# A new order of the time steps on the partitions, the last staging split over two engines, and the last store over two queues, in a one-core early-fusion block

## The edit

Three things change. First, partition 64 tp + b of tile j now holds step 4 tp + j of the group: the four tiles of a partition are neighbouring steps. The host orders patches and indices so; transposes whose result must stay in order of time write two runs of 64 columns through `in_time_order`; the copies of `parts`, `seen`, the gate and the output between DRAM and SBUF become, for each partition, one run over the four tiles; `store_parts` is two transfers instead of one, with its counts doubled. Second, in the last stage ScalarE stages feature half 0 and GpSimd half 1, each with its own semaphore. Third, SyncE issues the output store of partitions 0 to 63, and ScalarE that of partitions 64 to 127, two groups after the group was staged.

```diff
--- before.py
+++ after.py
@@ -30,7 +30,7 @@
 
 EPS_LN = 1e-5
 PRIMED = 1
-PARTS_AHEAD = 16
+PARTS_AHEAD = 32
 
 
 def early_fusion_kernel(nc, patches, wtok, idx, embs, wtxt, w_in, w_proj, b_beta, w_out,
@@ -110,11 +110,14 @@
         gate = sb(whole, "gate", [P, 2, NT, P])
         sq_in = [sem(f"sq_in{u}") for u in range(2)]
 
+        def in_time_order(bank, j):
+            return bank.rearrange("p (tp j b) -> p j tp b", tp=2, j=NT)[:, j]
+
         def load_gated(sp, g, u):
             for tp in range(2):
                 for dst, src in ((sq, sq_d), (gate, gate_d)):
-                    sp.dma_start(dst[B * tp:B * tp + B, u],
-                                 src[:, ds(g * TG + 1, TG), :].rearrange("b (j tp) f -> tp b j f", tp=2)[tp]
+                    sp.dma_start(dst[B * tp:B * tp + B, u].rearrange("p j f -> p (j f)"),
+                                 src[:, ds(g * TG + (1 + NT * tp), NT), :].rearrange("b j f -> b (j f)")
                                  ).then_inc(sq_in[u], 16)
 
         scan = whole.enter_context(ExitStack())
@@ -217,7 +220,7 @@
             kqT_stored = [primed[f"kqT_stored{u}"] for u in range(2)]
             compacted = sem("compacted")
             parts_step, parts_ready = sem("parts_step"), sem("parts_ready")
-            PARTS_STORES = 16
+            PARTS_STORES = 32
             ksq_ready, kss_ready, beta_in_ready = sem("ksq_ready"), primed["kss_ready"], sem("beta_in_ready")
             opb_ready = primed["opb_ready"]
             opb_stored = [primed[f"opb_stored{u}"] for u in range(2)]
@@ -229,7 +232,7 @@
                 sp.wait_ge(opb_ready, n + 1 + PRIMED)
                 for j in range(NT):
                     for tp in range(2):
-                        sp.dma_start(kvb_d[:, ds(n * TG + (2 * j + tp), 1)].rearrange("q o s f -> q (o s) f"),
+                        sp.dma_start(kvb_d[:, ds(n * TG + (NT * tp + j), 1)].rearrange("q o s f -> q (o s) f"),
                                      opb[B * tp:B * tp + B, u, j, 0:3 * P]).then_inc(opb_stored[u], 16)
 
             def store_columns(sp, n, u):
@@ -241,8 +244,10 @@
 
             def store_parts(sp, n, u):
                 sp.wait_ge(parts_ready, n + 2)
-                sp.dma_start(parts_d[ds(n * TG, TG)].rearrange("(j tp) b q f -> (tp b) j (q f)", tp=2),
-                             parts[:, u].rearrange("p j q f -> p j (q f)")).then_inc(parts_stored[u], 16)
+                for tp in range(2):
+                    sp.dma_start(parts_d[ds(n * TG + NT * tp, NT)].rearrange("j b q f -> b j (q f)"),
+                                 parts[B * tp:B * tp + B, u].rearrange("p j q f -> p j (q f)")).then_inc(
+                                     parts_stored[u], 16)
 
             def compact(sp, n, u):
                 sp.wait_ge(opb_stored[u], (n - u) * (STORES // 2) + STORES + PRIMED)
@@ -655,8 +660,8 @@
                         pe.wait_ge(p2_read_act, n + 1 + PRIMED)
                         pe.wait_ge(kn_ready, n + 1 + PRIMED)
                         for j in range(NT):
-                            nc.tensor.transpose(ps[:, 4, j * P:(j + 1) * P], opb[:, u % 2, j, KO:KO + P], ident[:])
-                            mm = nc.tensor.transpose(ps[0:NS, 5, j * P:(j + 1) * P], opb[:, u % 2, j, QO:QO + NS],
+                            nc.tensor.transpose(in_time_order(ps[:, 4, :], j), opb[:, u % 2, j, KO:KO + P], ident[:])
+                            mm = nc.tensor.transpose(in_time_order(ps[0:NS, 5, :], j), opb[:, u % 2, j, QO:QO + NS],
                                                      ident[:])
                         mm.then_inc(kqT_ps, 1)
 
@@ -711,7 +716,7 @@
                 return x.rearrange("p (s n i) -> p s n i", n=NB, i=NS)
 
             def weight(r, h, X):
-                w = route[:, r // TG, (r % TG) // 2, :, r % 2, h, 8 * X:8 * X + 8]
+                w = route[:, r // TG, (r % TG) % NT, :, (r % TG) // NT, h, 8 * X:8 * X + 8]
                 return w.rearrange("p n s -> p s n").unsqueeze(3).to_broadcast([P, 8, NB, NS])
 
             R = [ps[:, X, 0:2 * P] for X in range(2)]
@@ -761,15 +766,15 @@
                         for q in range(2):
                             sp.wait_ge(flushed[q], b * 64 + (64 + PRIMED))
                         for tp in range(2):
-                            sp.dma_start(seen[B * tp:B * tp + B],
-                                         sq_d[:, ds(b * TG, TG), :].rearrange("b (j tp) f -> tp b j f", tp=2)[tp]
+                            sp.dma_start(seen[B * tp:B * tp + B].rearrange("p j f -> p (j f)"),
+                                         sq_d[:, ds(b * TG + NT * tp, NT), :].rearrange("b j f -> b (j f)")
                                          ).then_inc(seen_in, 16)
 
                     def store_gate(b):
                         sp.wait_ge(seen_ready, b + 1)
                         for tp in range(2):
-                            sp.dma_start(gate_d[:, ds(b * TG, TG), :].rearrange("b (j tp) f -> tp b j f", tp=2)[tp],
-                                         seen[B * tp:B * tp + B]).then_inc(gate_out, 16)
+                            sp.dma_start(gate_d[:, ds(b * TG + NT * tp, NT), :].rearrange("b j f -> b (j f)"),
+                                         seen[B * tp:B * tp + B].rearrange("p j f -> p (j f)")).then_inc(gate_out, 16)
 
                     def batch(b, v, first, last):
                         for p in range(4):
@@ -1214,7 +1219,7 @@
                         pe.wait_ge(xt_read, g * DK + PRIMED)
                         for j in range(NT):
                             for k in range(DK):
-                                mm = nc.tensor.transpose(ps[:, 6 + k, j * P:(j + 1) * P],
+                                mm = nc.tensor.transpose(in_time_order(ps[:, 6 + k, :], j),
                                                          xn[:, u, j, k * P:(k + 1) * P], ident[:])
                         mm.then_inc(xt_ps, 1)
 
@@ -1523,33 +1528,49 @@
                         mm.then_inc(up_ps, 1)
 
 
-        staged, out_ps, sum_ready, stored = sem("staged"), sem("out_ps"), primed["sum_ready"], sem("stored")
+        staged, out_ps, sum_ready, stored = [sem(f"staged{k}") for k in range(DK)], sem("out_ps"), primed["sum_ready"], sem("stored")
 
         with nc.Block() as block:
             def stage_src(g, k):
-                return XT[:, k, :, ds(g * TG, TG)].rearrange("p b t -> p t b")
+                return XT[:, k, :, ds(g * TG, TG)].rearrange("p b (tp j) -> p tp j b", tp=2)
 
             def stage_dst(u, k):
-                return stg[:, u, k].rearrange("p (t b) -> p t b", b=B)
+                return stg[:, u, k].rearrange("p (j tp b) -> p tp j b", tp=2, b=B)
+
+            def store_operands(g, tp):
+                return (out[:, ds(g * TG + NT * tp, NT), :].rearrange("b j d -> b (j d)"),
+                        H[B * tp:B * tp + B, ds(g * NT, NT), :].rearrange("p j d -> p (j d)"))
 
             @block.scalar
             def _(act):
                 def stage(g, u, first):
                     if not first:
                         act.wait_ge(out_ps, g - 1)
-                    for k in range(DK):
-                        nc.scalar.activation(stage_dst(u, k), stage_src(g, k), ACT.Copy).then_inc(staged, 1)
-
-                for g in range(2):
-                    stage(g, g, True)
-                for i in range(1, NG // 2):
-                    for u in range(2):
-                        stage(i * 2 + u, u, False)
+                    nc.scalar.activation(stage_dst(u, 0), stage_src(g, 0), ACT.Copy).then_inc(staged[0], 1)
+
+                def store_second_half(g):
+                    act.wait_ge(sum_ready, g + 1 + PRIMED)
+                    act.dma_start(*store_operands(g, 1)).then_inc(stored, 16)
+
+                for g in range(NG):
+                    stage(g, g % 2, g < 2)
+                    if g >= 2:
+                        store_second_half(g - 2)
+                store_second_half(NG - 2)
+                store_second_half(NG - 1)
+
+            @block.gpsimd
+            def _(pool):
+                for g in range(NG):
+                    if g >= 2:
+                        pool.wait_ge(out_ps, g - 1)
+                    nc.gpsimd.tensor_copy(stage_dst(g % 2, 1), stage_src(g, 1)).then_inc(staged[1], 1)
 
             @block.tensor
             def _(pe):
                 def turn(g, u, first):
-                    pe.wait_ge(staged, g * 2 + 2)
+                    for k in range(DK):
+                        pe.wait_ge(staged[k], g + 1)
                     if not first:
                         pe.wait_ge(sum_ready, g - 1 + PRIMED)
                     for j in range(NT):
@@ -1580,10 +1601,7 @@
             def _(sp):
                 for g in range(NG):
                     sp.wait_ge(sum_ready, g + 1 + PRIMED)
-                    for tp in range(2):
-                        sp.dma_start(
-                            out[:, ds(g * TG, TG), :].rearrange("b (j tp) d -> tp b j d", tp=2)[tp],
```

(8 more changed lines are left out.)

## What the kernel has to compute

```python
h = tok_ref(x, W)                                    # image patches -> 36 steps
h = concatenate([h, txt_ref(x_txt, embeddings)], 1)  # text -> 108 steps more
h = h + attn_ref(layernorm(h), ...)   # for every step, in order of time:
    kn = k_t / (norm(k_t) + 1e-6)
    retrieved = einsum('bnij,bnj->bni', S, kn)
    S_upd = tanh(beta_t * S + outer(v_t - retrieved, kn))
    S = (1 - w) * S + w * S_upd                      # w: two of four blocks, by softmax
    Sq = einsum('bnij,bj->bni', S, q_t)
    out_t = einsum('bn,bnd->bd', sm, Sq * (Sq * sigmoid(Sq)))
h = h + ffn_ref(layernorm(h), ...)    # for every batch row: 2 of 8 experts, chosen by
                                      # the mean over time; down, gelu, up
```

## Baseline

| | before |
|---|---|
| time, median of 3 (lowest to highest) | 1698.64 us (1698.49 to 1700.46) |
| the profiled execution's own time | 1701.05 us |
| its span in the profile | 1698.9 us |
| mean granted TensorE clock | 0.965 |
| busy: PE, DVE, POOL, ACT | 1466.0, 1417.3, 1169.8, 829.4 us |
| DMA over the span | 177.52 MB, mean 104 GB/s |

### Profiler output for the unedited kernel

How to read it: one execution, slowest core, us unless ns; L and a number is a source line. 1 busy time by engine, 2 the same in 40 slices (tenths; PEclk the granted TensorE clock), 3 DMA queues, 4 the chain that set the end, 5 groups by cost and what they waited for, 6 DMA issues and landing times. The chain is left out here.

```text
span 1698.9 us, 37971 instructions
## 1 busy us (share of the span) xinstructions
PE 1466.0 (86%) x13128; PEld 1005.9 (59%) x13273; DVE 1417.3 (83%) x2265; ACT 829.4 (49%) x1482; POOL 1169.8 (69%) x834
## 2 busy tenths in 40 slices
PE   7999999838888888888888888888888888499895
PEld 5666767425555555555555555555555555367794
DVE  4777776558999999999999999998999999488785
ACT  1454545414444444444444444443444444267688
POOL 6553550017888888888888888887888888565450
PEclk9999999968999999999999999998999999699898
DMA  3243232346466546555654655564465562342007
GB/s 130 69 103 112 84 114 83 111 110 116 103 119 119 102 114 118 102 113 116 127 99 116 121 97 110 114 129 94 102 118 107 113 121 64 111 108 63 2 2 223
DMA packets 194854, 177.52 MB, mean 104 GB/s; under 512 B 76252, under 2 KB 179798, under 8 KB 185066
## 3 DMA queue, kind: packets, MB, share of 16 engines
q1 hardware_dynamic: 186618, 171.81, 45.6%
q10 hardware_dynamic: 2928, 2.25, 0.7%
q0 software_dynamic: 5120, 1.05, 0.6%
HBM read 138.76 MB, written 48.73 MB: 110 GB/s over the span
## 5 line engine op out<-in xcount | busy, mean ns | idle before, releaser
L834 POOL TENSOR_TENSOR keep<-S,route 128x1024 f32<-128x1024 f32 x286 | 561.7, 1964 | 0.0
L933 PE MATMUL ps<-delta,KV 16*128 16x128 f32 x4608 | 415.0, 296 | 80.3 <-ACT ps L861 63.7
L831 POOL TENSOR_TENSOR decayed<-S,brep 128x512 f32<-128x512 f32 x286 | 370.8, 1297 | 160.7 <-DVE S L1003 145.1
L933 PEld LDWEIGHTS ps<-delta,KV 16*128 16x128 f32 x4608 | 312.7, 187 | 271.5 <-issue 197.5
L865 ACT ACTIVATE ps<-ps 128x512 f32<-128x512 f32 x288 | 167.6, 582 | 471.0 <-PE ps L933 467.8
L1003 DVE TENSOR_TENSOR S<-ps,keep 128x1024 f32<-128x1024 f32 x288 | 352.6, 1224 | 26.8 <-DVE ps L997 0.5
L997 DVE TENSOR_TENSOR ps<-ps,route 128x1024 f32<-128x1024 f32 x288 | 352.1, 1223 | 1.6 <-ACT ps L867 1.5
L861 ACT ACTIVATE ps<-decayed 128x512 f32<-128x512 f32 x288 | 173.3, 602 | 126.3 <-POOL decayed L831 99.0
L904 PE MATMUL ps<-S,held 128*32 128x128 f32 x4640 | 202.2, 292 | 35.1 <-DVE S L1003 11.9
L987 DVE TENSOR_TENSOR ps<-ps,S 128x512 f32<-128x512 f32 x288 | 202.4, 703 | 15.3 <-remote 5.3
L335 POOL DMA_INDIRECT xcat<-emb_dram,rel_g x128 | 129.2, 1009 | 115.6 <-DVE xcat L363 75.8
(11 more groups left out here) (182 smaller groups left out, 1698.6 us busy)
## 6 DMA issues: line engine op xcount, KB each, us to landing
brep<-beta_dram SPq DMA_DIRECT2D x280, 256.0 KB, 4.8
kvb_dram<-opb SPq DMA_DIRECT2D x144, 96.0 KB
route<-route_dram SPq DMA_DIRECT2D x72, 128.0 KB, 2.7
out_dram<-held SPq DMA_DIRECT2D x36, 256.0 KB, 3.9
parts_dram<-wtok_sb SPq DMA_DIRECT2D x18, 384.0 KB, 5.0
keyT_dram<-kT SPq DMA_DIRECT2D x18, 256.0 KB, 2.5
KV<-kvb_dram SPq DMA_DIRECT2D x288, 16.0 KB
KV<-kvb_dram SPq DMA_DIRECT2D x36, 128.0 KB
```

Of the source, the lines that this page charges most:

```text
L831: nc.gpsimd.tensor_tensor(decayed[:, X], S[:, at(1, X)], brep[:, (r // 2) % 2, r % 2, X * UNIT:(X + 1) * UNIT], ALU.mult).then_inc(decayed ...
L834: nc.gpsimd.tensor_tensor(grouped(keep[:, of_half(X)]), grouped(S[:, of_half(X)]), weight(r, 1, X), ALU.mult).then_inc(keep_ready, 1)
L933: mm = nc.tensor.matmul(ARG[a][X][:, u * P:(u + 1) * P], KV[32 * c:32 * c + 16, r // TG, r % TG, 2 * X + m, :], delta[32 * c:32 * c + 16, ...
```

## A guess before measuring

The prediction took ScalarE's 36 staging copies to bound the last stage, with the scan's hand-over also on the path. Its terms, -7 -0.5 -2 -1 = -10.5 us, gave 1688 us, range 1680 to 1694.

## Measured

The edit saved 0.75% of the run time.

The kernel after the change takes 1686.76 us (median of 6, 1682.31 to 1689.72) against 1698.57 us before (1697.83 to 1700.49): 0.9925 of the time, 95% interval 0.9911 to 0.9939. The profiled execution took 1689.72 us, its span is 1687.9 us, its mean granted clock 0.968.

What follows compares the result with a forecast made beforehand.

Steps and rivals of the forecast that it cites:

- The loop: Last stage: a group falls from about 2.0 to 1.6 us, saving 18 x 0.4 = 7 us.
- the hand-over from the scan: Behind the scan: GpSimd's first operands wait 16.2 us behind load, store and load; longer pieces save 2 us.
- the bound of 1.30 us: Last stage: price of GpSimd's staging copy, taken from a product of the same size that reads one operand more.
- the feared 2.5 us: Last stage, strongest way to the other side: GpSimd's strided copy takes 2.5 us, the loop 45 us, the whole about 1705 us.
- The 1.95 us: Last stage, a close next limit: TensorE's 8 transposes take 1.1 us in one place but 1.95 in another.
- The queue: Last stores of the last stage: running on two queues saves perhaps 0.5 us.
- The later loads: Stage behind the scan: GpSimd waited 9.5 us for later loads; 1 us saved.
- Scan and projection: TensorE, VectorE and GpSimd set the pace there and their instructions keep their sizes: nothing saved.

Runs made afterwards that it cites:

- the one-queue kernel: The changed kernel with ScalarE's `store_second_half` taken out, so SyncE issues both output stores: 1692.92 us, ratio 0.9979, last stage 40.9 us.

## Review

### Why the prediction was right, and where it was not

**The outcome.** The forecast was 1688 us with a range of 1680 to 1694; 1686.76 us were measured. In the traces the forecast sum of -10.5 us came out as -11.0. Its parts did less well, so that it came out this close is partly luck. The loop of the last stage gave 9.9 us instead of 7, the stores behind it cost 0.8 us where 0.5 was to be saved, the hand-over from the scan gave 0.3 instead of 2 (counted from the scan's last product to GpSimd's first product behind it), and the loads behind that 1.4 instead of 1. The other stages gave 0.2.

**The main cause.** The last stage had two limits side by side, and the change takes both away. ScalarE copied both feature halves of a group, 36 copies of 0.98 us busy each, and the one queue of stores moved no more than about 270 GB/s, 0.52 MB of a group in 1.9 us. The stage took 43.8 us before and 34.7 us after. With the staging split over ScalarE and GpSimd alone it took 41.1 us, with the second queue alone 43.1 us, with the two together and nothing else 35.1 us. So each alone saved 2.7 and 0.7 us, and both together 8.7 us. The whole times say the same: 1694.38, 1698.16 and 1689.65 us, against 1697.83, 1699.41 and 1697.83 us for the kernel before; the second is not to be told from it. The new order of the steps adds 0.4 us in the last stage, and was worth 1.7 us between the scan and that stage: the way from one to the other took 194.7 to 195.2 us in the five traces with the new order and 196.2 to 197.1 us in the four with the old.

**The loop (-7 us forecast).** The reading of the bound was right: the chain of waits lay on ScalarE's copies. The size was 9.9 us, 39.0 to 29.1 us from the first copy to the last sum. The forecast took 1.6 us a group, a copy and an issue one behind the other on ScalarE. It was 1.50 us, and by another chain, for an issue starts while the copy before it still runs: ScalarE waits for a sum, issues its store (0.77 us in one turn of the trace), copies (1.09), TensorE transposes (1.10), VectorE adds (1.22), with gaps 4.35 us for three groups. GpSimd's copy took 1.08 us busy, under the bound of 1.30 us read from a product of the same size, so the feared 2.5 us for its strided source did not come. The 1.95 us that TensorE had needed for a group in one place did not become the limit either: the granted clock was 1.00 (2.4 GHz) from 1664 to 1682 us, where the kernel before had a mean of 0.80 in its last 24 us, and eight transposes took 1.09 us.

**The queue (-0.5 us forecast).** This is the step that failed most. The limit of the stores was read from the share of the DMA engines, 0.87 for 252 GB/s, hence 290 GB/s, and put down to pieces of 1 KB. The step took busy engines for the only way in which transfers can be held back, and a share of 1 for their ceiling. With two queues the 1 KB pieces went at 332 to 339 GB/s and a share of 1.05 to 1.06, and with one queue 4 KB pieces went at 270 GB/s and a share of 0.81. Without the second queue the changed kernel's last stage took 40.9 instead of 34.7 us: 6.2 us for a part that the forecast gave 0.5. It was hidden in the term of the loop, which assumed that the transfers would keep up. Behind the last sum nothing was saved: that part grew from 4.8 to 5.6 us. A store now took 4.8 us from issue to landing at the median, where it had taken 3.9, so fuller DMA engines are the likely cause; no run separated it.

The Trainium skill, DMA: Bandwidth & Descriptors, Rules for kernel authors, says that spreading DMAs over the issuing engines does not raise bandwidth and only saves issue time. This case differs: 270 GB/s on one queue, 350 GB/s on two, with the same transfers. The issue time was not what was saved either, for an issue costs 0.60 us where nothing holds it up, and with a quarter of the bytes 36 of them on one queue kept up with the sums (last stage 30.3 us instead of 40.9).

**The hand-over from the scan (-2 us forecast).** It gave 0.5 us on SyncE's way from the last load of `seen` to GpSimd's first product, 12.7 to 12.2 us. Counted from the scan's last product it is 0.3 us, as that came 0.2 us earlier beside SyncE's issues. The forecast had the path wrong. It took a load of 5.1, a store of 2.9 and a load of 3.0 us as one chain in front of GpSimd. But GpSimd's first wait names POOLq as its releaser, the end of the scan's block, and not a load, and its first operands had been asked for before the last gate was stored. What it waited for is SyncE, which in that block still has eight loads to issue, the last gate to store, that store's landing to wait for, the last step's output to store, and that landing to wait for. The timeline before (start, duration; the eight loads L116 end at 1463.05):

```profile
1456.47 1.30 SPq L764 DMA_DIRECT2D seen<-sq_dram  x2
1457.81 0.62 SPq L116 DMA_DIRECT2D held<-sq_dram  x1
...
1462.43 0.62 SPq L116 DMA_DIRECT2D gate<-gate_dram  x1
1463.09 1.29 SPq L771 DMA_DIRECT2D gate_dram<-seen  x2
...
1466.28 1.29 SPq L752 DMA_DIRECT2D sq_dram<-delta  x4
...
1469.19 1.26 POOL L1104 TENSOR_TENSOR held<-gate,held 128x512 f32<-128x512 f32 x1 [16.24 <-POOLq L732]
```

The last gate was ready at 1461.4 us, but SyncE still had issues of loads before it, and stored the gate from 1463.09 us; so a shorter load of `seen` could gain nothing here. Each of the eight issues takes 0.62 us, and 0.60 us with the new order. After the change they end at 1462.75 us, and these 0.3 us and 0.2 us at the gate's store and landing are the whole gain:

```profile
1456.49 1.15 SPq L769 DMA_DIRECT2D seen<-sq_dram  x2
...
1457.68 0.60 SPq L119 DMA_DIRECT2D held<-sq_dram  x1
...
1459.82 0.63 ACT L878 ACTIVATE seen<-seen 128x512 f32<-128x512 f32 x1 [5.45 <-DMA seen<-sq_dram]
...
1462.15 0.60 SPq L119 DMA_DIRECT2D gate<-gate_dram  x1
1462.79 1.23 SPq L776 DMA_DIRECT2D gate_dram<-seen  x2
...
1465.81 1.29 SPq L757 DMA_DIRECT2D sq_dram<-delta  x4
...
1468.70 1.26 POOL L1109 TENSOR_TENSOR held<-gate,held 128x512 f32<-128x512 f32 x1 [15.79 <-POOLq L737]
```

The longer pieces changed the transfers little: over the whole kernel the load, the store and the load went from 5.1, 2.9 and 3.0 to 5.2, 2.7 and 2.8 us.

**The later loads (-1 us forecast).** From the first product of that stage to the last stage the traces differ by 1.4 us. GpSimd's wait for loads fell there from 9.5 to 7.1 us, and its wait for TensorE rose from 13.1 to 14.4. This term held.

**Scan and projection (nothing forecast).** The scan took 1079.7 us before and 1080.1 us after, and what is ahead of it 378.9 and 378.3 us: held. The second transfer for `parts` cost nothing that can be seen.

### What to carry to other kernels

Before one of two limits is taken away, put a price on the other in the unit of the loop: here 1.96 us of copies and 1.9 us of stores a group, so that one part alone gave 0.7 or 2.7 us and both gave 8.7. In the kernel with the staging split alone, issues took longer than an idle one (0.97 against 0.60 us at the median) while the DMA share was under 1 (0.91), and the one queue limited the stores; where a trace looks like that, putting half of the transfers on a second queue is worth a try. Read which event ended a wait before transfers are put in front of it: here it was the end of a block on SyncE, and much of the way there was the order of the issues on that engine, which longer pieces hardly shorten.

### What the runs showed of the hardware that was not expected

- One queue moved 263 to 273 GB/s of these stores, with pieces of 1 KB and of 4 KB alike, at DMA shares of 0.89 to 0.91 and 0.81 to 0.85; two queues 339 GB/s (1 KB, share 1.06) and 355 GB/s (4 KB, share 0.99). What inside the queue sets the 270 GB/s stays open. It was seen for stores from SBUF to DRAM on SyncE's queue only; no run had all of them on ScalarE's. As the share reached 1.06, GB/s divided by the share is no ceiling.
- Not every part of the 1.50 us a group after the change is told apart. The engines alone do 1.3 us (the one-queue kernel: 25.4 us to the last sum); the issues on ScalarE's queue grew from 0.50 us at the start to 0.91 us at the median while the DMA share was 0.99. That the full DMA engines stretch the issues, and these the chain, is argued from those rows; no run separated it.
- A store whose destination had an outermost size of 2 ran at 53 GB/s with a share of 0.13, two of sixteen engines, and made the kernel 143 us longer than the kernel before. The Trainium skill, DMA: Bandwidth & Descriptors, Why a DMA increments its semaphore by 16 and not by 1, says that the number of engines is the largest divisor up to 16 of the slowest dimension's sizes on both sides; by that rule it is two here, and the trace agrees (0.13 is 2/16).
- The same scan took 1071.8 us in one trace and 1081.2 us in another, with no difference between the two kernels but in the last stores; the run of 1071.8 us had the mean granted clock 0.972 over the whole, the kernel before 0.965. A difference of 5 us in the whole time of a kernel like this one says little unless the stage is measured by itself.
